# Cross-attention stack on eight cores: two key pieces of the wide layers take another place in the opening

**Trace summary.** The page is one execution under the profiler, slowest core; times in us unless marked ns, Lnnn a source line. Parts: engine busy times, 40 slices in busy tenths (PEclk is TensorE's granted clock), DMA queues, the critical chain, the costliest instruction groups (busy, mean ns, idle before and its releaser), DMA issues.

```text
span 402.1 us, 8441 instructions; the slowest of 8 cores (399.3 to 402.1 us)
## 1 busy us (share of the span) xinstructions
PE 382.0 (95%) x3250; PEld 336.8 (84%) x3250; DVE 242.6 (60%) x498; ACT 241.4 (60%) x459; POOL 123.4 (31%) x149
## 2 busy tenths in 40 slices
PE   6988998998999999999999999999999999999897
PEld 5887897887899766688899999999878888889897
DVE  6678667584766577635452554345737546676742
ACT  4686854836786565456654754646447556575662
POOL 2365734552041034105523504162304111111300
PEclk9999999999999999999999999999999999999999
DMA  6648234220316122100250253023001301131001
GB/s 161 170 104 237 80 132 104 81 80 2 97 63 203 60 80 78 52 2 3 80 183 2 80 184 130 2 79 107 2 0 54 106 2 55 52 107 55 0 2 54
DMA packets 10392, 31.38 MB, mean 78 GB/s; under 512 B 1328, under 2 KB 4208, under 8 KB 10352
## 3 DMA queue, kind: packets, MB, share of 16 engines
q1 hardware_dynamic: 10352, 30.83, 24.7%
HBM read 29.26 MB, written 0.52 MB: 74 GB/s over the span
## 4 chain that ended last, share of the span: by engine, by line
PE 64%; issue 19%; DVE 5%; POOL 4%; ACT 4%; DMA 3%; SPq 0%; POOLq 0%; ACTq 0%; DVEq 0%
PE bank L511 33%; PE bank L922 6%; PE bank L762 6%; PE bank L904 4%; PE bank L817 2%; PE bank L882 2%; POOL probs_wide L1867 2%; PE bank L836 2%; DMA kv_raw<-in_kv 2%; PE bank L491 2%; PE bank L665 2%; POOL rstd L1796 1%; PE bank L894 1%; ACT q_block L1101 1%; PE bank L645 1%
## 5 line engine op out<-in xcount | busy, mean ns | idle before, releaser
L1867 POOL TENSOR_TENSOR probs_wide<-exp_wide,inv_sum 128x256 f32<-128x256 f32 x32 | 19.6, 613 | 116.4 <-DVE inv_sum L1678 116.4
L1261 ACT ACTIVATE q_wide<-bank,columns 128x512 f32<-128x512 f32 x32 | 22.0, 687 | 35.8 <-PE bank L511 35.7
L1380 DVE TENSOR_TENSOR chain_lo<-chain_raw,chain_hi 128x1024 fp32r<-128x1024 f32 x26 | 33.3, 1287 | 12.4 <-ACT chain_hi L1035 12.2
L511 PE MATMUL bank<-xT_hi,chain_hi 128*128 128x256 f32 (+1 forms) x148 | 38.6, 342 | 1.5 <-DVE chain_lo L1373 0.7
L511 PE MATMUL bank<-xT_lo,chain_hi 128*128 128x256 f32 (+1 forms) x148 | 36.7, 329 | 0.1
L1820 POOL TENSOR_TENSOR kv_lo<-kv_raw,kv_hi 128x512 fp32r<-128x512 f32 x21 | 28.6, 1381 | 25.2 <-ACT kv_hi L1041 23.0
L511 PE MATMUL bank<-xT_hi,chain_lo 128*128 128x256 f32 (+1 forms) x148 | 36.3, 326 | 0.0
L1796 POOL TENSOR_TENSOR rstd<-rstd,minus_half 128x2 f32<-128x2 f32 x14 | 10.1, 722 | 70.3 <-DVE rstd L1422 70.2
L922 PE MATMUL bank<-chain_hi,head_hi 128*128 128x256 f32 x104 | 30.4, 292 | 0.0
L1035 ACT ACTIVATE chain_hi<-chain_raw 128x1024 fp32r<-128x1024 f32 x26 | 27.1, 1051 | 4.7 <-PE bank L922 3.3
L511 PE MATMUL bank<-kv_hi,cT_hi 128*128 128x256 f32 x128 | 27.7, 298 | 2.0 <-ACT early_store L1057 2.0
(11 more groups left out here) (200 smaller groups left out, 1072.2 us busy)
## 6 DMA issues: line engine op xcount, KB each, us to landing
chain_raw<-in_chain SPq DMA_DIRECT2D x26, 512.0 KB, 4.1
kv_raw<-in_kv SPq DMA_DIRECT2D x10, 768.0 KB, 4.8
contexts<-in_kv SPq DMA_DIRECT2D x5, 768.0 KB, 5.3
chain_raw<-in_chain SPq DMA_DIRECT2D x4, 256.0 KB, 9.1
v_there<-v_here SPq DMA_DIRECT2D x8, 128.0 KB, 3.1
rows<-in_rows SPq DMA_DIRECT2D x1, 640.0 KB, 9.2
contexts<-in_ctx SPq DMA_DIRECT2D x2, 256.0 KB, 4.0
x<-in_x SPq DMA_DIRECT2D x1, 512.0 KB, 8.0
```

The source lines that it names most:

```text
L511: mm = pe.matmul(to, stationary(left, k), moving(right, k), start=(n == 0 and k == 0), stop=(n == len(parts) - 1 and k == depth - 1))
L1261: nc.scalar.activation(q_wide[:, h % 2, :], front[0][:, :], ACT.Identity, bias=col(f"bq_w{i}", h)).then_inc(front_read[0], 1)
L1380: nc.vector.tensor_tensor(chain_lo[:, at, :], chain_raw[:, b % CHAIN_RAW, :], chain_hi[:, at, :].bitcast(F32), ALU.subtract).then_inc(chai ...
L1867: nc.gpsimd.tensor_tensor(probs_wide[:, h % 2, :, :], exp_wide[:, h % 2, :, 0:SEQ], inv, ALU.mult).then_inc(w_normed, 1)
```

**Old kernel.**

| what | value |
|---|---|
| time, median of 2 runs | 403.97 us (403.41 to 404.52) |
| profiled execution's own time | 403.99 us |
| its span, slowest core (all cores) | 402.1 us (399.3 to 402.1) |
| busy share of the span: PE, PEld | 95%, 84% |
| busy share: DVE, ACT, POOL | 60%, 60%, 31% |
| granted TensorE clock | 1.00 in every stretch of 5 us of the opening |
| chain that ended last, by engine | PE 64%, issue 19%, DVE 5%, POOL 4%, ACT 4%, DMA 3% |
| `x` in its DMA: issued, time to landing | 3.44 us, 8.0 us |
| TensorE's waits in the first 45 us | 7.3 us in all |

**Reference program.**

```python
def L0(x, c):                       # narrow: 16 heads of 16
    a = layer_norm(c) * gamma + beta
    Q, K, V = x @ Wq.T, a @ Wk.T, a @ Wv.T
    x = x + tanh(gate) * (softmax(Q K^T * 16**-0.5) V) @ Wo.T
def L1(x, c):                       # narrow: 16 heads of 16, keys from c itself, then an MLP
    x = x + attend(layer_norm(x) @ q_w + q_b, c @ k_w + k_b, c @ v_w + v_b) @ cproj_w
    x = x + gelu(layer_norm(x) @ fc_w + fc_b) @ proj_w
def L2(x, c): ...                   # attention over channels
def L3(x, c):                       # two wide layers: 16 heads of 128, then an MLP
    for n in (1, 2):
        kh = concat(c @ wk[n] + bk[n], bias_k[n])      # 16 heads x 128
        vh = concat(c @ wv[n] + bv[n], bias_v[n])
        x = x + (softmax(qh kh^T / sqrt(128)) vh) @ wo[n]
    x = x + gelu(layer_norm(x) @ w_fc1 + b_fc1) @ w_fc2
```

**Change tried.** On TensorE the two key pieces leave their place in front of `narrow_key(0, 0)`: piece 0 goes between the second half of the narrow keys and the first queries, piece 1 behind the first queries, in front of the first narrow scores. On ScalarE the two `read_key` calls move as well: the first goes behind the second half of `x`'s high part, the second behind `narrow_read_key(0, 1)`. No instruction is added or taken away.

```diff
@@ the tensor engine's program
                 turn_given("ctx", s, c)
             for s in range(2):
                 turn_normal("ctx0", s, c_norm)
-            for piece in range(2):
-                key_or_value(piece)
             narrow_key(0, 0)
             pe.wait_ge(x_loaded, 16)
             for s in range(2):
                 turn_given("x0", s, x)
             narrow_key(0, 1)
+            key_or_value(0)
             for s in range(2):
                 first_queries(s)
+            key_or_value(1)
             narrow_score(0, 0)
             for s in range(2):
                 narrow_value(0, s)
@@ the scalar engine's program
             chain_high_half(0, FIRST_HALF[0])
             turned_high("ctx0", 1, c0T_hi)
-            read_key(0, 0)
             given_high_part("x0", 0, xT_hi)
             chain_high_half(0, 1 - FIRST_HALF[0])
             given_high_part("x0", 1, xT_hi)
-            read_key(0, 1)
+            read_key(0, 0)
             chain_high_half(1, FIRST_HALF[1])
             narrow_read_query(0, 0)
             narrow_read_key(0, 1, range(KT * QH))
+            read_key(0, 1)
             first_kv_high(1)
             narrow_read_value(0, 0)
             narrow()
```

**After the run.** The edit cost 0.64% of the run time.

The changed kernel took 406.28 us (median of 11 runs) against 403.56 us for the kernel before (10 runs): 1.0064 times as long, with a 95% interval from 1.0052 to 1.0077, or +2.6 us. The forecast was 404.0 us, with a range from 402.8 to 405.3 us.

The account below looks back on a forecast made before the run. TensorE's summed work from 10.4 us on was taken to bound the opening; 0.96 us of waits removed against 1.1 to 1.2 us of new idling gave 0.0 to +0.2 us, hence 404.0 us, range 402.8 to 405.3 us.

Parts of the forecast that it names:

- TensorE's work bounds the opening: Opening from 10.4 us on: TensorE nearly always busy, bounded by the sum of its work, which the change leaves the same.
- The waits for the query weights and for the query block: TensorE behind the two key pieces: waits of 0.74 and 0.22 us, together 0.96 us, were to go.
- TensorE idles 1.1 to 1.2 us in front of the narrow keys: From about 10.4 to 11.5 us TensorE was to wait for the low part of the key weights, ready at 11.53 us.
- the sum is 0.0 to +0.2 us: Net shift of the first scores, to start at about 21.1 to 21.4 us instead of 21.20 us.
- The clock stays at 1.00: TensorE's granted clock, 1.00 throughout before, was expected to stay there despite the new idle stretch.
- a fall to half: TensorE's clock at half until 15 us would add 3 to 4 us, giving 407.5 us; chance less than one in ten.
- What the opening loses or gains moves to the end: Behind the first scores: first values, exchange, then the 7.67 us load of the second wide weights, which moves with the exchange.
- The late key read on ScalarE: Last key read, now before the second half of the first wide weights on ScalarE, was said not to release the load.

**Why the prediction was wrong.**

The main cause of the loss is that the key pieces, 2.86 us of work that needs nothing but the raw context and its own weights, had covered the time in which ScalarE and VectorE prepare the narrow key weights. Without them TensorE idles there, and on most cores its clock falls to half afterwards. Of the 2.88 us that the opening became longer on the typical core (10.85 to 13.73 us from the last transposes of the normalised context to the first narrow scores), 1.28 us come with the idle time, net of the waits it replaced (the one core that kept its clock took 12.13 us; the waits alone differ by 1.41 us), and 1.60 us are the clock. Measured in the time, the kernel became 0.64% or 2.6 us slower (medians 403.56 and 406.28 us). The spans of undisturbed cores on another chip split the loss the same way: a median of 400.25 us before the change (four cores), 401.7 us for the changed kernel with the idle time filled by dummy transposes, so that the clock stays up (40 cores), and 403.0 us for the changed kernel (40 cores).

1. *TensorE's work bounds the opening, and the changed kernel does the same work.* Right only from the narrow keys on: no instruction was added, and behind their start TensorE had no wait until the scores on core 7, the typical one. In front of them the bound is ScalarE's and VectorE's preparation of the key weights.

2. *The waits for the query weights and for the query block disappear, 0.96 us.* The mechanism was right and the size was off. They did disappear. But 0.96 us was the number of core 1 (0.74 + 0.22), the slowest core of the profiled execution; the other seven cores had only 0.38 to 0.42 us to give back. The prediction took one core, the slowest, for all.

3. *In exchange TensorE idles 1.1 to 1.2 us in front of the narrow keys, the sum is 0.0 to +0.2 us.* This step failed in size, again because one core stood for all. On core 1 the idle time was indeed 1.14 us, but six of the eight cores had 1.80 to 1.89 us. There TensorE was done with the transposes earlier, while the key weights were ready no sooner: on core 1 the last transposes began at 9.85 us and the narrow keys at 11.65 us, on core 7 at 9.22 and 11.68 us. What sets that start on core 7 is 3.7 us of ScalarE, nearly without a break, from the high part of the context to that of the key weights, and 0.70 us more on VectorE. So the net was +1.28 us and not +0.1 us, by the core that kept its clock against the usual 10.85 us of before (that core itself had taken 11.17 us before).

4. *The clock stays at 1.00; a fall to half has less than one chance in ten and would cost 3 to 4 us.* This step failed, and it is the larger part. Seven cores of eight fell to 0.50 for some 3.4 us, from shortly before 13 to just after 16 us on core 7. It cost 1.60 us there, about half of the time spent at half clock, and not 3 to 4 us: from 11.5 to 15 us are 3.5 us, of which half clock can cost only half, and the prediction counted all of it. That it is the idle time that brings the clock down, and that the clock costs the time, is shown by filling: with 12 transposes of the identity, which nobody reads, in the idle stretch of the changed kernel the clock stayed at 1.00 on all cores, and the time fell from 406.6 to 405.04 us on the same chip, while the narrow keys started no sooner behind the last transposes of the context.

5. *What the opening loses or gains moves to the end about one to one.* Right as far as the runs can tell. When dummy work made the opening of the kernel before 1.53 us longer, the time rose by 0.35% (0.02% to 0.69%), 1.4 us, an interval too wide to prove it alone. From the first scores to the end core 4 took 379.8 us before and 380.0 us after; on all cores it was 379.6 to 381.0 us before and 379.7 to 380.9 us after.

6. *The late key read on ScalarE is harmless.* Right. With ScalarE's order changed alone the kernel took 0.9998 times as long as before (0.9963 to 1.0032).

The prediction did name the clock as the strongest way to a slower end, 407.5 us. That this lies near the measured 406.28 us is luck: it put the clock at about twice its cost and the idle time at almost nothing. Its chance of less than one in ten was the larger error: the idle stretches of the kernel before, 0.9 and 1.3 us on core 1, had left the clock at 1.00, and a further one close behind them was taken to do so too.

**What to carry to other kernels.**

Work that depends on little is worth most in front of work whose inputs are still being prepared; before it is moved, follow the chain that prepares what then comes first (here five steps of ScalarE and one of VectorE), on several cores, not on the slowest alone. A new idle stretch on TensorE can cost more than its own length: here, with other idle time close ahead, the next 3.4 us ran at half speed on most cores. So such a stretch is filled with real work, or with dummy transposes if there is none, which gave back 1.5 us here but not the length of the stretch itself. Compare a core that kept its clock with one that didn't in the same trace: in the opening it splits the two costs without another run. Their whole spans do so less well: over all runs on the first chip the cores that kept the clock took 402.1 us (median of 18) and the others 403.05 us (median of 74), 0.95 us and not 1.60 us, and in the trace the core that kept it had begun the stretch later than every other, at 9.98 us against 8.86 to 9.85 us.

**What the runs showed of the hardware.**

- Single waits of TensorE of no more than 1.9 us, 1.2 and 1.8 us with only four transposes between them on most cores, were followed by about 3.4 us at half clock. The fall came when TensorE was busy again (core 7: idle until 11.68 us, granted clock 1.00 at 11 to 12 us, 0.50 from 13 us).
- The same two waits, 1.18 and 1.80 us, some 0.8 us later on core 4 left the clock at 1.00, in the same execution. On another chip it was again one core of eight, with the same two waits (1.18 and 1.79 us). Idle time alone doesn't decide; what else does was not settled here.
- With 16 dummy transposes in the new idle stretch of the changed kernel all eight cores of the chip went to 0.81 at 20 to 22 us, six of them after more than 10 us of work without a wait, two after 8 to 9 us. With the same 16 transposes in the kernel before, where two waits of 0.16 and 0.23 us remain, the same chip granted 1.00 until past 110 us (one trace each). The Trainium skill, "TensorE: Matmul & The Clock Gate", section "Seeing it yourself", has a limiter that takes a whole die to 13/16 of the clock once three of its cores run dense matmuls; 0.81 on all cores agrees with it. What keeps it away for longer in one kernel than in the other was not tried.
- Cores differ in when their weights are ready: with one key piece put back in front of the narrow keys the wait for the key weights was 0.19 us on one core and 1.04 us on another of the same execution. With both pieces in front no core waited for them.
